# A factorisation-machine kernel on one core: seven fields per block by matmul, and one field of six tiles row by row

**Profile.** The page is one execution under the profiler, slowest core; times in us unless marked ns, Lnnn a source line. Parts: engine busy times, 40 slices in busy tenths (PEclk is TensorE's granted clock), DMA queues, the critical chain, the costliest instruction groups (busy, mean ns, idle before and its releaser), DMA issues.

```text
span 618.1 us, 4905 instructions
## 1 busy us (share of the span) xinstructions
PE 448.1 (72%) x1758; PEld 355.2 (57%) x1758; DVE 324.0 (52%) x305; ACT 216.9 (35%) x341; POOL 288.8 (47%) x310
## 2 busy tenths in 40 slices
PE   5822212996987959695978959596997878599846
PEld 4711001784875838484766748484876757377522
DVE  6830030680955547383855367380965649456451
ACT  7740010451452444143352434141452534132112
POOL 6777774046272736547272736546172726400000
PEclk9965555798896969798896959788997968699955
DMA  7422221042022311242122312242023312100000
GB/s 187 133 23 13 13 14 9 9 125 21 12 22 63 81 14 21 12 123 23 13 23 80 62 12 24 12 122 22 11 22 92 44 6 12 10 1 1 0 1 0
DMA packets 16897, 22.98 MB, mean 37 GB/s; under 512 B 6084, under 2 KB 15958, under 8 KB 15961
## 3 DMA queue, kind: packets, MB, share of 16 engines
q0 software_dynamic: 9600, 5.09, 14.9%
q1 hardware_dynamic: 7272, 17.58, 8.5%
HBM read 22.60 MB, written 0.04 MB: 37 GB/s over the span
## 4 chain that ended last, share of the span: by engine, by line
another core or an unknown queue 29%; PE 28%; DVE 24%; issue 16%; ACT 2%; DMA 0%; DVEq 0%; ACTq 0%
PE cand L591 11%; PE cand L592 11%; DVE gates L323 7%; DVE masked L343 6%; DVE low L328 3%; DVE sums L368 2%; DVE sums L365 2%; DVE picks L348 1%; PE bank_b L622 1%; PE cand L622 1%; PE cand L615 1%; PE bank_b L615 1%; DVE pick_sums L360 1%; PE bank_b L604 1%
## 5 line engine op out<-in xcount | busy, mean ns | idle before, releaser
L274 POOL DMA_INDIRECT rows<-table,row_idx x300 | 287.7, 959 | 245.7 <-DVE sums L368 143.3
L591 PE MATMUL cand<-high,gates 128*128 128x462 f32 x812 | 331.4, 408 | 70.3 <-issue 70.3
L592 PE MATMUL cand<-low,gates 128*128 128x462 f32 x812 | 327.1, 403 | 67.6 <-issue 67.1
L591 PEld LDWEIGHTS cand<-high,gates 128*128 128x128 f32 x812 | 168.6, 208 | 107.7 <-issue 89.7
L592 PEld LDWEIGHTS cand<-low,gates 128*128 128x128 f32 x812 | 168.0, 207 | 107.3 <-issue 89.0
L343 DVE TENSOR_TENSOR masked<-cand,mask 128x924 f32<-128x924 f32 x58 | 64.7, 1116 | 262.0 <-remote 235.9
L348 DVE TENSOR_REDUCE picks<-masked 128x66 f32<-128x924 f32 x58 | 110.0, 1897 | 2.0
L470 ACT ACTIVATE gates<-distance,one 128x512 fp32r<-128x512 bf16 x116 | 77.0, 710 | 76.9 <-remote 76.9
L456 ACT CAST bank_a<-codes 128x512 f32<-128x512 f16 x28 | 16.5, 590 | 246.9 <-DVE gates L323 230.5
L462 ACT ACTIVATE distance<-codes,minus_key 128x512 bf16<-128x512 f16 x112 | 74.1, 710 | 0.0
L323 DVE TENSOR_SCALAR gates<-bank_a,key_of 128x512 fp32r<-128x512 f32 x87 | 59.9, 743 | 0.0
(11 more groups left out here) (79 smaller groups left out, 91.4 us busy)
## 6 DMA issues: line engine op xcount, KB each, us to landing
stage<-tabs SPq DMA_DIRECT2D x7, 1617.0 KB
rows<-table,row_idx POOLq DMA_INDIRECT x300
codes<-codes_dram SPq DMA_DIRECT2D x28, 128.0 KB
stage<-tabs SPq DMA_DIRECT2D x7, 231.0 KB, 3.9
idx_raw<-sparse SPq DMA_DIRECT2D x1, 208.0 KB, 2.5
w_sb<-w2t SPq DMA_DIRECT2D x1, 128.0 KB
xT<-dense_rows SPq DMA_DIRECT2D x1, 120.0 KB
w_sb<-w1x SPq DMA_DIRECT2D x1, 80.0 KB
```

Source lines behind the costliest of these rows:

```text
L274: pool.indirect_dma_start(out=rows[t % RING][:, g * W:(g + 1) * W], out_offset=None, in_=table[:, :], in_offset=bass.IndirectOffsetOnAxis( ...
L591: nc.tensor.matmul(to, gate, high[f % 2][:, k, :], start=(k == 0), stop=False)
L592: last = nc.tensor.matmul(to, gate, low[f % 2][:, k, :], start=False, stop=(k == CHUNKS - 1))
```

**Timings so far.**

| of before | value |
|---|---|
| median of three runs | 619.37 us |
| the profiled execution's own time | 619.91 us |
| its span in the trace | 618.1 us |
| TensorE matmul busy, instructions | 448.1 us (72%), 1758 |
| VectorE busy | 324.0 us (52%) |
| ScalarE busy | 216.9 us (35%) |
| GpSimd busy, indirect DMAs | 288.8 us (47%), 300 |
| VectorE idle before the mask of a product, releaser not on record | 235.9 us, 23 times |
| GpSimd waiting for VectorE's tile sums | 143.3 us, 11 times |
| VectorE's sums of three successive tiles begin at | 266.12, 300.87, 335.51 us |
| GpSimd's indirect DMAs within a tile follow each other in | 1.25 us |
| mean granted clock of TensorE | 0.811 |

**Computes.**

```python
sp_emb = emb_tables[fidx, sp_input]              # (2048, 26, 32): one row of each field's table
lin_vals = lin_tables[fidx, sp_input, 0]
lin_output = ds_input @ lin_w.T + lin_b + jnp.sum(lin_vals, axis=1, keepdims=True)
s = jnp.sum(sp_emb, axis=1)
bi_pooled = 0.5 * (s * s - jnp.sum(sp_emb * sp_emb, axis=1))
x = jnp.concatenate([bi_pooled, ds_input], axis=1)   # 45 values
h = jax.nn.relu(x @ w1.T + b1)                       # 256
h = jax.nn.relu(h @ w2.T + b2)                       # 128
out = jax.nn.sigmoid(h @ fw.T + fb + lin_output)
```

**Patch.**

- Every block has seven fields on TensorE, so there are 28 jobs, and every tile has 19 fields left.
- In tiles 2, 4, 7, 9, 12 and 14 the last field is not gathered by GpSimd: SyncE loads 32 row numbers at a time into registers and starts one DMA of a single row (132 bytes) for each of the 128 samples, 768 in all. GpSimd issues 298 indirect DMAs.
- Tile t is summed after job 2t + 1 (tiles 0 to 13); tiles 14 and 15 are summed after the jobs.
- The dense layers of blocks 0 and 1 lie among jobs 26 and 27; those of block 2 come after the last job, ahead of block 3's.
- The tables and the codes are loaded from ScalarE's queue instead of SyncE's, and the outputs have a place each instead of two in turn.

In the diff a line of "..." marks what is left out (buffers, semaphores, the steps of the row numbers).

```diff
     TB = 4
     N = TB * P
     BLOCKS = TILES // TB
-    PEF = [MMF - 1, MMF - 1, MMF - 1, MMF]
+    PEF = [MMF] * BLOCKS
     GF = [F - PEF[t // TB] for t in range(TILES)]
     GMAX = max(GF)
+    BY_ROW = [2, 4, 7, 9, 12, 14]
+    PF = [GF[t] - (t in BY_ROW) for t in range(TILES)]
     SQ, SUM, BOTH = slice(0, E), slice(E, 2 * E), slice(E, E + W)
     LIN = slice(2 * E, 2 * E + 1)
...
     CASTS = {FIRST_OF[f - 1] + g: (f, g) for f in range(1, MMF) for g in range(PIECES)}
-    TILE_AT = {2 * t + 2: t for t in range(12)}
-    TILE_AT[26], TILE_AT[27], TILE_AT[28] = 12, 13, 14
+    PACED = TILES - 2
+    TILE_AT = {-(-(t + 1) * NJ // PACED) - 1: t for t in range(PACED)}
+    assert len(TILE_AT) == PACED and TILES - 1 not in BY_ROW
     LAST = TILES - 1
     SPLIT = GF[LAST] - 3
     def gathered_until(t):
-        return 16 * sum(GF[u] for u in range(t % RING, t + 1, RING))
+        return 16 * sum(PF[u] for u in range(t % RING, t + 1, RING))
+    def rows_until(t):
+        return 16 * P * sum(u in BY_ROW for u in range(t % RING, t + 1, RING))
     def codes_until(j):
...
     TURN, L1A, L1B, L2, L3 = range(5)
     AT = {(0, 3): TURN, (1, 5): L1A, (2, 1): L1B, (2, 6): L2, (3, 4): L3}
-    HIDDEN = {LAST_OF[m] + 2: m for m in range(BLOCKS - 1)}
-    assert len(HIDDEN) == BLOCKS - 1 and max(HIDDEN) == NJ - 1
+    HIDDEN = {LAST_OF[m] + 2: m for m in range(BLOCKS) if LAST_OF[m] + 2 < NJ}
+    SHOWN = len(HIDDEN)
+    assert SHOWN == BLOCKS - 2
     COLS = [slice(0, N)] * 3 + [slice(0, N - P), slice(N - P, N)]
     BLOCK = [0, 1, 2, 3, 3]
...
             sp.dma_start(b2_sb[:, :], b2c).then_inc(weights_in, 16)
             sp.dma_start(fw_sb[:, :], fwc).then_inc(weights_in, 16)
             sp.dma_start(wl_sb[:, :], wlx).then_inc(weights_in, 16)
-            sp.wait_ge(codes_out, 16)
-            def load_codes(j):
-                f, b = JOBS[j]
-                src = codes_dram[f * TILES + b * TB:f * TILES + (b + 1) * TB, :].rearrange("t p -> (t p)")
-                sp.dma_start(codes[j % 3][:, :], src.unsqueeze(0).broadcast_to([P, N])).then_inc(codes_in[j % 3], 16)
-            for j in range(1, 4):
-                load_codes(j)
-            for f in range(1, MMF):
-                sp.wait_ge(low_made, casts_until(f - 1, CHUNKS - 1))
-                sp.dma_start(stage[:, :], tabs[f, :, :]).then_inc(stage_in, 16)
-                for j in range(FIRST_OF[f - 1] + 4, min(FIRST_OF[f] + 4, NJ)):
-                    sp.wait_ge(distance_made, (j - 2) * ACT_GATES)
-                    sp.wait_ge(key_copied, j - 3)
-                    load_codes(j)
+            sp.wait_ge(one_idx_made, 1)
+            for n, t in enumerate(BY_ROW):
+                if t >= RING:
+                    sp.wait_ge(reduced, 2 * (t - RING + 1))
+                c = slice(PF[t] * W, GF[t] * W)
+                for p in range(0, P, REGS):
+                    _, at = nc.values_load_multi_w_load_instructions(
+                        one_idx[R + n:R + n + 1, p:p + REGS], engines=[mybir.EngineType.SP], min_val=0,
+                        max_val=F * CATS - 1, skip_runtime_bounds_check_because="one_idx is clamped")
+                    for k in range(REGS):
+                        sp.dma_start(rows[t % RING][p + k:p + k + 1, c], table[bass.DynSlice(at[k], 1), :]
+                                     ).then_inc(one_by_one[t % RING], 16)
             for m in range(BLOCKS + 1):
                 sp.wait_ge(y_made, m + 1)
                 c = slice(BLOCK[m] * N + COLS[m].start, BLOCK[m] * N + COLS[m].stop)
-                sp.dma_start(out[c, :].rearrange("n o -> o n"), y[:, m % 2, COLS[m]]).then_inc(stored[m % 2], 16)
-            sp.wait_ge(stored[0], 16 * 3)
-            sp.wait_ge(stored[1], 16 * 2)
+                sp.dma_start(out[c, :].rearrange("n o -> o n"), y[:, m, COLS[m]]).then_inc(stored, 16)
+            sp.wait_ge(stored, 16 * (BLOCKS + 1))
         @block.gpsimd
         def _(pool):
...
                     pool.wait_ge(reduced, 2 * (t - RING + 1))
                 pool.nop(nofuse=True)
-                for g in range(GF[t]):
+                for g in range(PF[t]):
                     at = t * F + F - GF[t] + g
                     pool.indirect_dma_start(
                         out=rows[t % RING][:, g * W:(g + 1) * W], out_offset=None, in_=table[:, :],
...
+            nc.vector.tensor_scalar(one_idx[BASE:RR, :], col_raw[BASE:RR, :], (F - 1) * CATS, None,
+                                    ALU.add).then_inc(one_idx_made, 1)
...
                 if j in TILE_AT:
                     t = TILE_AT[j]
                     dve.wait_ge(gathered[t % RING], gathered_until(t))
+                    dve.wait_ge(one_by_one[t % RING], rows_until(t))
                     sum_rows(t, t, 0, GF[t])
             sum_pick_squares(BLOCKS - 1)
+            make_x(SHOWN)
+            dve.wait_ge(gathered[(LAST - 1) % RING], gathered_until(LAST - 1))
+            dve.wait_ge(one_by_one[(LAST - 1) % RING], rows_until(LAST - 1))
+            sum_rows(LAST - 1, LAST - 1, 0, GF[LAST - 1])
             make_x(BLOCKS - 1)
             dve.wait_ge(gathered[LAST % RING], gathered_until(LAST) - 16 * (GF[LAST] - SPLIT))
             sum_rows(LAST, LAST, 0, SPLIT)
...
             def sigmoid(m):
                 w = COLS[m]
                 act.wait_ge(y_done, m + 1)
-                if m >= 2:
-                    act.wait_ge(stored[m % 2], 16 * (m // 2))
-                nc.scalar.activation(y[:, m % 2, w], YP[m][0:1, w], ACT.Sigmoid).then_inc(y_made, 1)
+                nc.scalar.activation(y[:, m, w], YP[m][0:1, w], ACT.Sigmoid).then_inc(y_made, 1)
+            def load_codes(j):
+                f, b = JOBS[j]
+                src = codes_dram[f * TILES + b * TB:f * TILES + (b + 1) * TB, :].rearrange("t p -> (t p)")
+                act.dma_start(codes[j % 3][:, :], src.unsqueeze(0).broadcast_to([P, N])).then_inc(codes_in[j % 3], 16)
+            def load_table(f):
+                act.wait_ge(low_made, casts_until(f - 1, CHUNKS - 1))
+                act.dma_start(stage[:, :], tabs[f, :, :]).then_inc(stage_in, 16)
             for c in range(CHUNKS):
                 act.wait_ge(first_in[c], 16)
...
                 high_piece(0, c, c + 1)
                 if c >= DVE_GATES:
                     clip(0, c - DVE_GATES)
+            act.wait_ge(codes_out, 16)
+            for j in range(1, 4):
+                load_codes(j)
+            load_table(1)
             copy_keys(1)
             make_gates(1, 0, ACT_GATES)
+            load_codes(4)
             act.wait_ge(weights_in, 16 * 6)
             for j in range(NJ):
...
                     square_picks(LAST_OF.index(j - 1))
                 if j + 2 < NJ:
                     make_gates(j + 2, FIRST_ACT, ACT_GATES)
+                if j + 5 < NJ:
+                    load_codes(j + 5)
                 if j in HIDDEN:
                     relu1(HIDDEN[j], 0)
                 if j in CASTS:
...
                     relu1(HIDDEN[j], 1)
                     relu2(HIDDEN[j])
                     sigmoid(HIDDEN[j])
+                if j + 1 in FIRST_OF and FIRST_OF.index(j + 1) + 1 < MMF:
+                    load_table(FIRST_OF.index(j + 1) + 1)
                 if j in TILE_AT:
                     square_tile(TILE_AT[j])
             square_picks(BLOCKS - 1)
-            for m in (BLOCKS - 1, BLOCKS):
+            for m in range(SHOWN, BLOCKS + 1):
+                if m == BLOCKS - 1:
+                    square_tile(LAST - 1)
                 if m == BLOCKS:
                     act.wait_ge(gathered[LAST % RING], gathered_until(LAST) - 16 * (GF[LAST] - SPLIT))
                     square_rows(LAST, LAST, 0, SPLIT)
...
                             else:
                                 layer1(m, step - L1A)
             pe.wait_ge(picked, PAIRS)
+            turn_block(2)
+            layer1(2, 0)
+            layer1(2, 1)
+            layer2(2)
+            layer3(2)
             pe.wait_ge(picks_reduced, 2 * BLOCKS)
             for t in range(LAST - 3, LAST):
                 last = turn(BLOCKS - 1, t, [t])
...
     B = sp.shape[0]
     F, C, E = emb.shape
     H1, H2 = w1.shape[0], w2.shape[0]
-    P, M = 128, 8
+    P, M = 128, 7
     J, CHUNKS = 14, 7
+    BY_ROW = [2, 4, 7, 9, 12, 14]
     zero = np.zeros((1, H1), w1.dtype)
     one = np.ones((1, 1), w1.dtype)
     both = np.concatenate([emb, lin], axis=2)
...
     arrays = {
         "dense_rows": np.concatenate([np.ascontiguousarray(ds.T), np.ones((2, B), ds.dtype)], axis=0),
         "sparse": np.ascontiguousarray(sp.reshape(B // P, P, F).transpose(1, 0, 2)).reshape(P, (B // P) * F),
-        "cols": np.ascontiguousarray(sp[:, :M].T).reshape(M * (B // P), P),
+        "cols": np.concatenate([np.ascontiguousarray(sp[:, :M].T).reshape(M * (B // P), P),
+                                sp[:, F - 1].reshape(B // P, P)[BY_ROW]], axis=0),
         "table": both.reshape(F * C, E + 1),
         "tabs": by_lo(both[:M]),
```

(24 more changed lines are left out.)

**Forecast.** TensorE's work was taken to set the time. Removed work (-17.5 us), the longer end (+16 us) and the gathers (about -1 us) summed to close to -3 us, giving 616.5 us, range 598 to 650.

**Outcome.** Slower: a run takes 14.5% more time than it did.

The changed kernel takes 705.18 us (median of ten runs, 701.58 to 711.04) against 617.53 us for the kernel before in the same comparison: a ratio of 1.1449, with a 95% interval of 1.1395 to 1.1503. It is 88 us slower; 616.5 us had been forecast, in a range of 598 to 650. Medians are of all runs of a kernel, while a ratio compares only the runs that were in the chip's faster state.

The account below looks back on a forecast made before the run.

Parts of the forecast that it names:

- which just fits: SyncE's queue: 768 single-row transfers at an estimated 0.6 us each with register work, 77 us a tile, fitting before a tile's sums.
- stay with the gathers: TensorE during GpSimd's gathers: slow stretches costing some 9 us per tile were expected to remain; about -1 us for the gathers.
- the job less: TensorE's jobs: the 29th job, 56 matmuls, is removed from the path, saving about 11.5 us.
- a hidden block's layers: TensorE's last job: block 2's layers leave it, saving about 6 us; with the 29th job, -17.5 us.
- the longer end: After the jobs: block 2's layers run in the open and wait for VectorE's last sums, adding 16 us.
- block 3's turn: At the end: block 3 turns about 25 us after the last pick begins, instead of 9, 16 us later.
- The way to the other side: SyncE over 0.75 us a row, or rows slowing TensorE: tile 14 late or 2-3 us more per tile; near 650 us; slower 0.43.

**Why the prediction was wrong.**

**What the change costs, and where.** The change took the kernel from 617.5 to 705.2 us, and the cause is the stream of instructions with which SyncE fetches 768 single rows while GpSimd gathers. With the rows taken out and all else left, the kernel took 608.1 us, 9 us less than before; so the rows cost some 97 us. They do so in two ways. First, in every gather of a tile (19 indirect DMAs, some 23 us) TensorE runs at full pace at first, and then for a while starts a matmul only every 0.7 to 2.8 us. This slow part is longer when SyncE issues instructions too: in one gather of the kernel without rows it lasts 9.1 us, with 512 rows that nobody waits for 13.3 us (that kernel took 652.7 us), and with 1710 bare semaphore increments on SyncE, paced by GpSimd and with no small transfer at all, 16.0 us (675.7 us, 7.4% above the kernel before on the same chip). Second, SyncE itself falls behind: a row has three instructions, 32 rows take 15.6 us when GpSimd is quiet, and 15 take 60 us when it gathers. Tiles 4, 7, 9 and 14 were summed late, VectorE waited 71.8 us for them, and TensorE stood for 25 us in between, 24 of them in two stops. Of VectorE's total, 18.2 us fell at the end, but block 2's layers ran on TensorE meanwhile: from the last pick to the end it is 51.9 us, against 46.0 without rows. A late sum also frees its buffer late, so that GpSimd gathers two tiles without a pause; the slow part then lasted 39.1 us, where a single gather of the same kernel had 10.8. This happened twice, but once without rows too, for 33 us, so pairs alone don't explain the difference. By the traces the slow intervals are 70 us longer than without rows (272 against 202), TensorE's two stops add 24 us and the end 6 us: 100 us for a difference in span of 101.

**0.6 us a row, "which just fits".** This is the first step that failed. The prediction took the cost of an issue on SyncE from a stretch at the start of the run (0.43 to 0.47 us) and put register work on top. As the cost of a row with GpSimd quiet, 0.6 us was even high: 0.49 us was measured. But SyncE needs the rows while GpSimd gathers, and the mean was 0.87 us. The trace of before showed TensorE going from 75 matmuls in 15.3 us to 12 in 11.4 us in a gather, as "issue", that is, waiting for nothing on record. I read this as a matter of TensorE alone, and priced SyncE's instructions as if they were exempt. With the rows fetched from fixed places, one instruction each instead of three, SyncE got through 44 in the stretch in which it had got through 15, and no tile sum waited.

**The slow stretches "stay with the gathers".** This is the second failed step, and the larger term: the forecast kept TensorE's loss at some 9 us a tile, whatever SyncE does, and put the change in it at about -1 us for the whole kernel. The gathers are indeed needed: with 58 of them instead of 298 the kernel took 434 us, TensorE ran 287 matmuls in a stretch that has 23 in the changed kernel, and SyncE's rows took 0.51 us each. But the number of gathers does not fix the length of the slow parts; what SyncE issues in the meantime counts too: 70 us here, by the slow intervals of the traces. With rows that nobody waits for I again expected no loss, and it was 45 us.

**The forecast of the jobs and the end held.** I had priced the job less, with a hidden block's layers, at -17.5 us, and the longer end at +16 us, with block 3's turn 25 us after the last pick. In the traced execution without rows the last pick began 29.1 us earlier than before, of which 11 us are shorter slow intervals (202 against 213) and about 18 the work left out. Block 3's turn came 23 us after the last pick, and the end was 12.9 us longer (46.0 against 33.1). By the medians the kernel without rows was 9 us faster than before, where I had -3; its traced execution was the fastest of its five runs, so the traces show a larger gain (16 us) than the medians.

**The way to the other side was named, and priced too low.** I had written that over 0.75 us a row, or rows that slow TensorE, would give near 650 us. Both came true at once: 0.87 us a row, and slow intervals longer by 70 us, over 4 us for each of the 16 tiles where I had 2 to 3. That they also fed each other, late rows making paired gathers in which SyncE is slow again, fits the trace, but no run separates it. The time was 705 us.

**What to carry to other kernels.**

When an engine shows short instructions with "issue" gaps that come and go with another engine's work, reckon that other queues may be hit in that stretch too, and price new instructions there at the slow rate: here both TensorE and SyncE were hit, and a move of 29 ns took 700 ns. Work taken off one queue as many small instructions on another, three for each of 768 rows, cost here by the count of its instructions, which sets how long the stream runs beside the gathers, and not by its bytes. Before moving work to an idle queue, look at how fast that queue can issue in the stretch in which the work is needed; that it is idle says nothing about this.

**What the runs showed of the hardware.**

- While GpSimd issues indirect gathers (one every 1.25 us), instructions on TensorE's and SyncE's queues come to start on a grid of 0.70 us. From 40 to 100 us in the changed kernel SyncE's moves, register operations and DMA issues all have a median of 700 ns and mostly start 1.40 us apart, and matmuls mostly start 2.80 us apart. In the gathers shown the slow part begins 17.7 us after the gather in the kernel without rows and 11.0 us in the one with 1710 increments on SyncE (15 to 23 us and 11 to 15 us over all their single gathers behind the first four tiles). It mostly ends 2 to 5 us after the start of a tile's last indirect DMA, and 6 us after that of a pair. In the changed kernel a single gather so loses TensorE some 9 us (10.8 us, less 11 matmuls of 0.20 us) and two in a row some 35 (39.1 us, less 22 of them).
- What the queues share was not settled. It is not the transfer of program code itself: the instruction queues' packets took 0.1% of the DMA engines' span each in the changed kernel (13 and 28 packets), and from 40 to 100 us, where every instruction of SyncE was held up, there was one packet on each. The Trainium skill, page "Runtime: NRT & Kernel Launch", section "Instruction fetch mechanics", says that each engine's sequencer streams its program in blocks through a DMA queue of its own, at a mostly hidden cost; the small share of these packets agrees, and so the page doesn't explain the grid.
- The Trainium skill, page "SBUF — State Buffer", section "Who interferes with whom", has it that a DMA never contends with a compute engine. In these runs GpSimd's gathers do cost TensorE time (287 matmuls in 60 us with few gathers, 23 with all). No run shows that this happens at the memory's ports, so the sentence may hold there; the measurement decides what to plan with.
- TensorE's granted clock follows these stretches: 1.00 (the 2.4 GHz level) in the first 13.3 us of the two gathers in a row, 0.57 (mostly the 1.2 GHz level) in the 39.1 us after them, in which 22 matmuls ran. It comes on top of the slow issue and doesn't explain it: from 40 to 100 us, at a granted clock of 0.50, the changed kernel ran 23 matmuls, one in 2.6 us, against one in 0.20 us at 1.00. Half the clock falls far short of that factor of thirteen.
